# One semaphore wait of TensorE on VectorE, in the score loop of a chunked attention layer

**Profiler page.** One profiled execution on the slowest core, in us unless ns is written; L12 is line 12 of the kernel. 1 busy time (PEld: TensorE's weight loads), 2 busy tenths in 40 slices (PEclk: granted clock), 3 DMA queues, 4 the chain that ended last, 5 costly groups with the idle time before them and its releaser, 6 DMA issues.

```text
span 9025.6 us, 57897 instructions; the slowest of 8 cores (9005.8 to 9025.6 us)
## 1 busy us (share of the span) xinstructions
PE 3937.4 (44%) x15363; PEld 1331.8 (15%) x15363; DVE 2589.6 (29%) x6167; ACT 1076.7 (12%) x2860; POOL 24.5 (0%) x43
## 2 busy tenths in 40 slices
PE   0053343445433434656533433434534334456664
PEld 0011111111111111222211111111211111122221
DVE  0223343432433433101022333434234334310101
ACT  0001112110111120000000111111011111100000
POOL 0000000000000000000000000000000000000000
PEclk9975555556555556887866555555755555578897
DMA  8300000000000001121221000000000000022122
GB/s 175 100 19 1 0 1 0 0 14 0 0 0 0 1 0 28 33 45 35 54 75 35 0 1 0 1 0 1 14 1 0 1 0 1 14 42 42 28 41 85
DMA packets 416895, 201.02 MB, mean 22 GB/s; under 512 B 381764, under 2 KB 381764, under 8 KB 416582
## 3 DMA queue, kind: packets, MB, share of 16 engines
q10 hardware_dynamic: 378880, 92.35, 5.5%
q0 software_dynamic: 15984, 44.04, 2.6%
q1 hardware_dynamic: 21718, 60.94, 1.9%
HBM read 88.19 MB, written 44.05 MB: 15 GB/s over the span
## 4 chain that ended last, share of the span: by engine, by line
PE 30%; DVE 28%; DMA 12%; issue 12%; ACT 11%; ACTq 5%; DVEq 2%; SPq 0%; POOLq 0%
PE ps_strip L95 19%; DVE pool_a L95 17%; ACT pool_a L95 10%; DMA pool_q<-scr_wd 6%; PE ps_a L95 5%; DVE pool_q L95 5%; ACTq L95 5%; DVE C_sb L95 3%; PE ps_t L95 3%; PE ps_b L95 3%; DVEq L95 2%; DMA pool_q<-x 1%; DMA pool_a<-x 1%; DVE y_fm L95 1%; DVE ln_cols L95 1%
## 5 line engine op out<-in xcount | busy, mean ns | idle before, releaser
L95 PE MATMUL ps_strip<-xn,pool_a 128*128 128x512 bf16 x4096 | 1065.6, 426 | 723.2 <-DMA pool_a<-scr_wu 386.4
L95 PE MATMUL ps_strip<-pool_q 64*128 64x64 bf16 (+5 forms) x3040 | 818.8, 406 | 1125.4 <-DVE pool_a L95 846.1
L95 ACT ACTIVATE pool_a<-ps_strip 128x128 bf16<-128x128 f32 (+9 forms) x1600 | 790.5, 494 | 2004.4 <-PE ps_strip L95 1886.5
L95 PE MATMUL ps_strip<-pool_a 128*64 128x512 bf16 x1280 | 775.2, 606 | 466.4 <-DVE pool_a L95 463.8
L95 DVE TENSOR_TENSOR pool_a<-pool_a,pool_q 128x512 bf16<-128x512 bf16 x1280 | 886.1, 692 | 160.9 <-DVE pool_a L95 10.3
L95 DVE CAST pool_q<-ps_strip 128x512 bf16<-128x512 f32 (+1 forms) x224 | 206.0, 920 | 1797.4 <-PE ps_strip L95 1787.5
L95 PE MATMUL ps_a<-pool_a,C_sb 128*32 128x512 bf16 (+3 forms) x512 | 278.8, 545 | 1000.7 <-DVE C_sb L95 1000.7
L95 PEld LDWEIGHTS ps_strip<-xn,pool_a 128*128 128x128 bf16 x4096 | 430.7, 107 | 1356.6 <-issue 996.7
L95 DVE TENSOR_TENSOR pool_a<-pool_a,tri_sb 128x128 bf16<-128x128 bf16 x512 | 115.2, 225 | 1752.9 <-ACT pool_a L95 1752.9
L95 PEld LDWEIGHTS ps_strip<-pool_q 64*128 64x128 bf16 (+1 forms) x3040 | 238.3, 113 | 1436.8 <-issue 1389.7
L95 PE MATMUL ps_t<-id_sb,pool_a 128*64 128x128 bf16 (+2 forms) x1280 | 138.5, 256 | 685.9 <-DVE pool_a L95 559.6
(11 more groups left out here) (110 smaller groups left out, 2739.1 us busy)
## 6 DMA issues: line engine op xcount, KB each, us to landing
out<-pool_q SPq DMA_DIRECT2D x32, 512.0 KB
pool_a<-x SPq DMA_DIRECT2D x16, 512.0 KB
pool_a<-x POOLq DMA_DIRECT2D x16, 512.0 KB, 3.8
pool_q<-x SPq DMA_DIRECT2D x16, 512.0 KB
pool_q<-x POOLq DMA_DIRECT2D x16, 512.0 KB, 4.7
pool_q<-wg POOLq DMA_DIRECT2D x1, 6144.0 KB, 41.8
scr_wg<-pool_q SPq DMA_DIRECT2D x1, 6144.0 KB
pool_q<-wu POOLq DMA_DIRECT2D x1, 6144.0 KB, 41.3
```

What stands on the lines that cost most here:

```text
L95: inst = getattr(raw, op.name)(*op.args, **op.kw)
```

**Old kernel.**

| | before |
|---|---|
| time, median of 3 runs | 9042.04 us (9035.66 to 9060.2) |
| profiled execution, own time | 9027.41 us |
| its span on the slowest core | 9025.6 us |
| PE busy | 3937.4 us (44%) |
| DVE busy | 2589.6 us (29%) |
| ACT busy | 1076.7 us (12%) |
| PE waiting with a `ps_strip` matmul for a DVE result in `pool_a` | 1309.9 us, 1665 times |
| chain that ended last: PE / DVE / DMA / issue / ACT | 30% / 28% / 12% / 12% / 11% |

**Computes.**

```python
xn = layernorm(x)                                  # x: 16 x 2048 x 1024
q, k, v = (xn @ W.T).reshape(b, L, H, Dh)          # H = 16 heads, Dh = 64, seg = 64, r = L // seg = 32
scores = einsum('bnhd,bmhd->bhnm', q, k) / sqrt(Dh)
out_t = softmax(scores, block 0 or 1 back) @ v
att = softmax(scores, causal)
pcs = (att.reshape(b, H, r, seg, L) * exp(index_decays)).sum(axis=-2)
w = scan(carry * mega + pcs), normalized
out_lin = q_block @ einsum('bhrs,bshd,bshe->brhde', w, k, v)
s = (tw * out_t + (1 - tw) * out_lin) @ Wc.T
g = silu(ffn(xn))                                  # int weights, silu(gate) * up, down
out = x + s * g
```

**Change tried.** TensorE's second wait ahead of the score strip, the one for VectorE, is given for the first chunk of a head alone. The wait for ScalarE in the line above it stays, and so do the waits for VectorE at the start of chunks 4, 8 and 12 and ahead of every column sum.

```diff
             pe.inc(mm1)
             pe.wait(ac)
-            pe.wait(dv)
+            if c == 0:
+                pe.wait(dv)
             last = None
             for t in range((w + 511) // 512):
                 n = min(512, w - 512 * t)
```

**Outcome.** The edit saved 1.9% of the run time.

| | before | after |
|---|---|---|
| median of 8 runs each | 9036.51 us (9014.16 to 9060.2) | 8869.26 us (8864.01 to 8883.66) |
| ratio, 95% interval | | 0.9814 [0.98, 0.9828] |
| span of the profiled execution | 9025.6 us | 8868.7 us |
| PE / DVE / ACT busy | 3937.4 / 2589.6 / 1076.7 us | 3928.2 / 2590.7 / 1075.7 us |
| instructions on the core | 57897 | 57513 |

A forecast was written before the change was run, and what follows sets the result against it. The prediction took the serial path of TensorE, ScalarE and VectorE from chunk to chunk in the heads as the bound. With 0.49 us less in each of 384 chunks, 188 us in all, it forecast 8854 us, range 8830 to 8880 us.

The forecast's parts named there:

- the mask leaves the path: At the score strip: ScalarE alone reads it, so its last exponential releases TensorE and the mask runs beside the next strip.
- How many chunks: In the heads: 12 chunks per head get shorter, 384 in all.
- the gain for each chunk: From ScalarE's end to the strip's weight load: 0.62 - 0.11 = 0.51 us less, or 0.45 us; 0.49 us taken.
- the range of the sum: Over all affected chunks: 384 x 0.45 to 0.51 = 173 to 196 us saved, 188 us taken.
- The prediction's strongest way to no gain: Dense matmul slices: a tenth less granted clock returns some 190 us, time near 9045 us; within 0.3% given 0.03.

**Why the prediction was right, and which term was too large.**

**What was removed.** The prediction said that the score strip is read by ScalarE alone, so that ScalarE's last exponential releases TensorE and the mask leaves the path. That is what happened, and it is the main cause of the measured 167 us (9036.51 to 8869.26): before the change each affected chunk waited for the signal from ScalarE to VectorE (0.17 us) and then for the mask (0.225 us), 0.40 us in sum. The gap from ScalarE's end to the next weight load went from 0.51 to 0.11 us in the heads in partitions 0 to 63 and from 0.62 to 0.22 us in the others. Doubling the mask shows the cause directly. In the kernel before, a second mask brought 9207.87 us in place of 9052.62, and each of the 384 strips waited 0.327 us longer. In the changed kernel the second mask left the strips' wait for ScalarE at 729.0 us, and only the row factors of every fourth chunk paid, with 43.9 us; the time was 8930.89 us.

**How many chunks.** The prediction counted 12 of 16 chunks in 32 heads, 384. The trace of the kernel before has 384 strips that waited for the mask, and that of the kernel after has none. The core runs 384 instructions fewer, 57897 to 57513. The Trainium skill, page Perfetto Trace Analysis, section Identifying Dependency Chains, says that an instruction which waits for several engines may get extra semaphore instructions put before it; the count here agrees, with 384 waits and 384 instructions fewer.

**The term that was too large: the gain for each chunk.** From the 0.62 us between ScalarE's end and the weight load at the strip, the prediction subtracted 0.11 us, the same distance in the local part of the head, where TensorE waits for ScalarE alone. It got 0.51 us (0.45 at the least, 0.49 taken). The true gain was 0.40 us. Both readings came from a head in partitions 64 to 127, where the strip has one wait more than the local part: on TensorE's own semaphore, put in because the row group (the partitions that the operands lie in) changes between the products in `ps_c` and the strip. It stands behind the wait for ScalarE, and it stayed. Carried out ahead of the wait for ScalarE instead, it brought the gap from 0.22 to 0.11 us. So 0.11 us were booked as gain that belonged to an instruction which the change doesn't touch. The two terms that the change took away could be read at the strip itself: the mask's own duration and the hop ahead of it, 0.40 us. 384 x 0.40 = 154 us, against 188 us forecast; TensorE's waits fell by 155.7 us and the span by 156.9. Timed, it was 167 us, with an interval of 155 to 181 us.

**What was luck.** The range of the time, 8830 to 8880 us, held, but the range of the sum, 173 to 196 us, did not: the waits fell by 155.7 us, and that much off the 9042.04 us from which the forecast started would have been 8886 us. The measured 8869.26 us lies inside because the two medians lay some 11 us further apart than the waits account for, which the interval allows, and because the median before was 9036.51 us when both kernels were timed.

**A wait less to carry out.** In place of the mask's wait one that was already met, behind the wait for ScalarE, cost 0.11 us a chunk; the changed kernel with it took 8918.86 us, and its chunk loops were 42.2 us longer. This is not a further gain of the change on top of the 0.40 us: in the kernel before, the weight load of an even head came 0.11 us after the mask's end, and after the change 0.11 us after ScalarE's. The last wait to be met has that way to go in either case.

**The clock.** The prediction's strongest way to no gain was a lower granted clock in the dense stages, which were to lose a tenth of it, some 190 us. It didn't occur: over the eight slices of dense matmuls in the middle and at the end the granted clock was 0.84 and 0.83 before and 0.85 and 0.83 after, and the 4096 dense matmuls took 1065.6 us before and 1067.1 us after. Its price was also set too high: 190 us is about a tenth of all 1806 us of these slices, but TensorE's matmuls were busy in 1056 us of them, so a tenth less clock would have cost some 110 us, by an estimate from that busy time.

**What to carry to other kernels.**

A wait on "all that the other engine has been given so far" also waits for work that the next instruction doesn't need; ask of each wait which buffer it guards, and wait for the engine that last touches that buffer. Size the gain at the place itself, as the duration of what is skipped and the hop ahead of it; a hop borrowed from another place may have another number of waits behind it. Where several waits stand ahead of one instruction, put the one that is met last at the end; here that was worth 15.2 us in the trace, too little to be seen in the time (8862.02 us against 8869.26).

**What was not expected of the hardware.**

A semaphore wait that is already met still took about 0.11 us of TensorE's way when it stood behind the wait that is met last (0.22 against 0.11 us, and 0.32 against 0.22 us), and nothing when it stood ahead of it (0.11 us with the own wait moved forward). Some masks, 13 of 512, start 0.52 to 0.54 us after ScalarE's end and not 0.17, and they are those of the same heads and chunks in the traces before and after; before the change such a delay went into the strip as well (gaps up to 0.99 us), afterwards it doesn't. Why they start late wasn't studied.
